# First image's attention: the subtraction of the maximum moves from VectorE to GpSimd in six of seven chunks

### Which function is being tuned?

```python
attn = jnp.einsum('bhnpd,bhnqd->bhnpq', q, k) * scale      # 4x4 windows: 16 x 16 scores per head and window
attn = jax.nn.softmax(attn + bias, axis=-1)                # maximum, subtraction, exp, sum, division
out = jnp.einsum('bhnpq,bhnqd->bhnpd', attn, v)
...
x = x + _L0_conv_ref(_gn(x), ...)
x = x + _L1_conv_ref(_gn(x), L1_conv_weight)
x = x + _L2_conv_ref(_gn(x), L2_conv_W, L2_conv_b)
x = x + _L3_conv_ref(_gn(x), ...)
```

### Which lines change?

GpSimd subtracts the maximum for the twelve halves of the first six chunks (`POOL_SUBS` = 2 x 6); the last two halves stay on VectorE. The maxima go alternately to two buffers, so VectorE may write the next maximum while GpSimd still reads the one before, and waits for the subtraction of two halves back.

```diff
         mx = sb("score_max", [BP, SW * WPX])
+        mx_odd = sb("score_max_odd", [BP, SW * WPX])
...
+        def first_row_max(j):
+            return (mx_odd if j % 2 else mx)[:]
+
+        def first_subtract(eng, j):
+
+            e = first_E(j)
+            top = first_row_max(j).unsqueeze(1).to_broadcast([BP, WPX, SW * WPX])
+            eng.tensor_tensor(e, e, top, ALU.subtract).then_inc(scores_ready, 1)
...
             for T in (P[2], P[3], *S, P[0], P[1]):
                 rows = T.shape[1]
                 if T is P[0]:
+                    for j in range(POOL_SUBS):
+                        if j:
+                            pool.wait_ge(scores_ready, j)
+                        else:
+                            pool.wait_ge(zeroed, n)
+                        pool.wait_ge(first_max_ready, j + 1)
+                        first_subtract(nc.gpsimd, j)
                     pool.wait_ge(first_num_done, WROWS - 1)
...
                     first.inc(nc.vector.tensor_tensor(e4, e4, rel, ALU.add))
                     first.wait()
+                    if j:
+                        dve.wait_ge(first_max_ready, j)
                     first.inc(nc.vector.tensor_tensor(first_max, e[:, 0:8], e[:, 8:16], ALU.max))
...
-                    dve.wait_ge(scores_ready, j)
-                    first.inc(nc.vector.tensor_tensor(mx[:], first_max[:, 0], first_max[:, 1], ALU.max))
-                    first.wait()
-                    nc.vector.tensor_tensor(e, e, mx[:].unsqueeze(1).to_broadcast([BP, WPX, SW * WPX]), ALU.subtract
-                                            ).then_inc(scores_ready, 1)
+                    if j >= 2:
+                        dve.wait_ge(scores_ready, j - 1)
+                    nc.vector.tensor_tensor(first_row_max(j), first_max[:, 0], first_max[:, 1], ALU.max
+                                            ).then_inc(first_max_ready, 1)
+                    if j >= POOL_SUBS:
+                        dve.wait_ge(scores_ready, j)
+                        dve.sem_inc(held, 1)
+                        dve.wait_ge(first_max_ready, j + 1)
+                        first_subtract(nc.vector, j)
...
+POOL_SUBS = SUBS * (WROWS - 1)
```

### What did one profiled run look like?

One profiled execution on the slowest core, in us unless ns is written; L12 is line 12 of the kernel. 1 busy time (PEld: TensorE's weight loads), 2 busy tenths in 40 slices (PEclk: granted clock), 3 DMA queues, 4 the chain that ended last, 5 costly groups with the idle time before them and its releaser, 6 DMA issues.

```text
span 3030.6 us, 84780 instructions
## 1 busy us (share of the span) xinstructions
PE 2764.6 (91%) x39123; PEld 1174.9 (39%) x39123; DVE 2268.4 (75%) x2083; ACT 2050.0 (68%) x2344; POOL 23.5 (1%) x68
## 2 busy tenths in 40 slices
PE   4655899999999999999998999999999999989986
PEld 3642333433333333433333333433344333333333
DVE  8979996989589987989598977989598952341015
ACT  1117876778667776877677876877677874555644
POOL 0000000000000000000000000000000000000000
PEclk9877999999999999999999999999999999999998
DMA  1014667586667767585666766585667775766576
GB/s 65 11 24 57 81 84 100 76 102 103 87 80 94 92 98 102 76 108 87 97 87 87 92 100 94 81 109 87 97 79 100 93 97 76 97 79 95 76 108 180
DMA packets 37554, 267.99 MB, mean 88 GB/s; under 512 B 19280, under 2 KB 19920, under 8 KB 24784
## 3 DMA queue, kind: packets, MB, share of 16 engines
q1 hardware_dynamic: 37008, 261.77, 61.5%
q10 hardware_dynamic: 192, 0.80, 0.2%
HBM read 22.54 MB, written 12.04 MB: 11 GB/s over the span
## 4 chain that ended last, share of the span: by engine, by line
PE 53%; DVE 27%; issue 5%; ACT 5%; DMA 2%; SPq 1%; POOL 0%; POOLq 0%; DVEq 0%
PE conv_banks L891 33%; PE conv_banks L905 14%; DVE scores L1107 3%; DVE score_max L1115 3%; ACT pair L741 3%; DVE scores L1105 3%; DVE half L1092 3%; DVE score_max L1134 3%; DVE scores L1131 3%; DVE softmax_sum L1129 3%; DMA half<-half 2%; DVE half L1081 2%; DVE pair L1092 2%; PE conv_banks L881 2%; PE side_banks L818 1%
## 5 line engine op out<-in xcount | busy, mean ns | idle before, releaser
L741 ACT ACTIVATE pair<-conv_banks,b_cells 32x784 f32<-32x784 f32 x1384 | 1276.7, 922 | 451.1 <-PE conv_banks L905 374.5
L891 PE MATMUL conv_banks<-pair,w_cells 128*32 128x392 f32 x17664 | 1533.7, 496 | 23.6 <-ACT pair L741 14.2
L905 PE MATMUL conv_banks<-half,w_cells 64*32 64x392 f32 x18432 | 873.0, 502 | 81.0 <-ACT pair L741 23.7
L891 PEld LDWEIGHTS conv_banks<-pair,w_cells 128*32 128x32 f32 x17664 | 563.2, 108 | 941.1 <-issue 905.8
L741 ACT ACTIVATE half<-conv_banks,b_cells 32x392 f32<-32x392 f32 (+1 forms) x730 | 487.0, 667 | 184.3 <-PE conv_banks L905 121.8
L905 PEld LDWEIGHTS conv_banks<-half,w_cells 64*32 64x32 f32 x18432 | 328.5, 106 | 587.2 <-issue 555.9
L1092 DVE TENSOR_SCALAR pair<-conv_banks,b_cells 32x784 f32<-32x784 f32 x152 | 157.2, 1034 | 285.8 <-PE conv_banks L905 236.7
L727 ACT ACTIVATE scores<-scores 128x1792 f32<-128x1792 f32 x104 | 176.1, 1699 | 88.1 <-DVE scores L1189 43.5
L1105 DVE TENSOR_TENSOR scores<-qkv 128x1792 f32<-128x1792 f32 x98 | 198.0, 2020 | 27.8 <-ACT qkv L722 27.4
L1092 DVE TENSOR_SCALAR half<-conv_banks,b_cells 32x392 f32<-32x392 f32 (+1 forms) x230 | 151.4, 658 | 84.1 <-PE conv_banks L905 60.2
L1131 DVE TENSOR_TENSOR scores<-scores,qkv 128x1792 f32<-128x1792 f32 x98 | 198.4, 2025 | 3.4
(11 more groups left out here) (110 smaller groups left out, 1045.0 us busy)
## 6 DMA issues: line engine op xcount, KB each, us to landing
pair<-pair SPq DMA_DIRECT2D x384, 391.9 KB, 8.8
half<-half SPq DMA_DIRECT2D x348, 192.4 KB, 5.8
x_block<-in_xa SPq DMA_DIRECT2D x8, 784.0 KB, 9.6
stream<-in_xs SPq DMA_DIRECT2D x8, 784.0 KB, 4.8
x_scratch<-stream SPq DMA_DIRECT2D x7, 784.0 KB, 10.3
pair<-x_scratch SPq DMA_DIRECT2D x7, 784.0 KB, 13.4
out_dram<-pair SPq DMA_DIRECT2D x4, 1120.0 KB, 5.2
half<-half SPq DMA_DIRECT2D x174, 7.1 KB, 5.0
```

What stands on the lines that cost most here:

```text
L741: done = nc.scalar.activation(dst, src, ACT.Relu, bias=b_ap)
L891: done = nc.tensor.matmul(conv_ps[32 * q:32 * q + 32, n + b, 0:QN], w, P[row][:, QG * s + BG * (q // 2):QG * s + BG * (q // 2 + 1), BX * ( ...
L905: done = nc.tensor.matmul(conv_ps[32 * q:32 * q + 32, n + h, 0:QN], w_all[rows, at:at + 32], T[rows, QG * u + BG * (q // 2):QG * u + BG * ...
```

### What were the times without the change?

| | us |
|---|---|
| median of 3 runs | 3026.87 (3025.61 to 3033.72) |
| the profiled execution: time, span | 3032.72, 3030.6 |
| TensorE matmul busy | 2764.6 (91%) |
| VectorE busy | 2268.4 (75%) |
| ScalarE busy | 2050.0 (68%) |
| GpSimd busy | 23.5 (1%) |
| chain that ended last | TensorE 53%, VectorE 27%, ScalarE 5% of the span |

### Did it help?

New time over old: 1.0057, so slower.

The changed kernel takes 3048.53 us (median of 6 runs, 3044.27 to 3057.73), the kernel before on the same chips 3030.18 us (6 runs, 3025.61 to 3035.81): ratio 1.0057, 95% interval 1.0044 to 1.0071, so 13 to 22 us slower. The profiled execution took 3044.71 us with a span of 3042.9 us.

The account below looks back on a forecast made before the run. VectorE was taken to set the pace where the change acts; 3026.87 us plus 14.2 lost minus 1.1 won gave about 3040 us, between 3002 and 3058 in eight cases of ten, with chance 0.62 of slower.

Parts of the forecast that it names:

- VectorE sets the pace: Where the change acts, VectorE is busy 19.33 of 20.00 us, so a microsecond saved or lost there should reach the end.
- The two engines take turns: First six chunks: VectorE's instructions reading two SBUF tensors stand still while GpSimd subtracts; assumed, as no row showed both.
- GpSimd needs about 3.8 us for one subtraction: One half-chunk subtraction of 1792 elements on GpSimd: 3.1 to 4.6 us from memset rows, 3.8 taken.
- Eight halves: Eight of the twelve moved halves: VectorE stands for all of GpSimd's 3.8 us, relieved of 2.02; 14.2 us lost.
- Four second halves: Chunks three to six: reciprocal and product, 2.05 us, run beside GpSimd, leaving 1.75 us wait against 2.02; 1.1 us won.
- The strongest way to the other side: Engines do not hinder each other, 3.8 us hide behind 6.56 us, all 24.2 us go: 3003 us; chance 0.22.

### Why was the prediction right?

The main cause: while GpSimd subtracts, VectorE's instructions with two SBUF inputs (and once a normalisation) have to wait, so a subtraction that took 2.06 us of VectorE's line (the next instruction started 2.25 us after the maximum's start before and 0.19 after) was replaced by a wait of 3.66 us or a little more in eight of the twelve halves and of about 2.07 us in the other four. The kernel went from 3030.18 to 3048.53 us, ratio 1.0057 (1.0044 to 1.0071); forecast were 13 us more, about 3040 us, and slower as the likeliest side. With the change kept but GpSimd clearing the same tiles for 3.24 us in place of subtracting, so that it reads nothing, the kernel took 3003.97 us against 3031.6 us before, 27.6 us less (interval 21 to 32): the hand-over to GpSimd costs little by itself, and the loss comes from the two engines meeting.

- *VectorE sets the pace, so what it wins or loses reaches the end.* Right. The first six of the stage's seven chunks grew by 14.6 us, and the traces stay 12 to 17 us apart from there to the end.
- *The two engines take turns.* Assumed there without a row that shows both engines at work; it is right, and now shown. In the trace of the changed kernel one instruction after each first half's maximum takes 5.68 in place of 2.02 us. With VectorE's bias addition replaced by two reductions with one SBUF input, they ran in 4.08 us with GpSimd at work and without, and the change made the kernel 8.9 us faster than the same edit on the kernel before (3049.29 against 3058.2 us).
- *GpSimd needs about 3.8 us for one subtraction*, worked out from the time per element of two memsets. Measured: 3.97 us where nothing is in its way. Close, but partly by luck: the working guessed two or three passes and took the middle, and 3.97 us is 2.5 times the 1.59 us that one clearing of 128x1792 took in the run where GpSimd only writes.
- *Eight halves, after which VectorE waits for all of GpSimd's subtraction, lose 1.78 us each, 14.2 in all.* Right in kind, a little too high: the waits are 3.66 us (one 3.77, a product of 5.79 us behind the first chunk's second half) and each half was relieved of 2.06 us, so 7 x 1.60 + 1.71 = 12.9 us.
- *Four second halves win, 1.1 us in all, because the reciprocal and the product from PSUM run beside GpSimd.* Those two do run beside it, at 1.55 and 0.39 us. But the weighing behind them takes 5.95 in place of 3.88 us; 2.07 us lost against 2.06 won is nothing, so this step failed in its size: a wait of 1.75 us was forecast. GpSimd's subtraction took 3.97 and not 3.8 us, and it started 0.2 us behind the reciprocal.
- *Not in the sum:* the later exponential. In the second chunk it put off ScalarE's copy of q, k and v, and VectorE waited 2.25 us for it where it had waited 0.55: 1.7 us. Thus 12.9 + 0 + 1.7 = 14.6 us, what the six chunks grew by; forecast were 13.1. That the two lie so close is partly luck: 1.3 us too much in the eight halves nearly makes up for 1.1 us that were not won, and the 1.7 us were not foreseen. The stage's tail added 0.8 us, and the interval of the measured ratio, 13 to 22 us, holds this sum; the forecast one, 13.1, lies just under its lower edge. The medians are 18.4 us apart; no row accounts for the 3 us beyond 15.4, and runs of the changed kernel lie 13 us apart among themselves.
- *The strongest way to the other side, 3003 us if the engines do not hinder each other.* It did not come, but its price was about right: in the run in which GpSimd only writes, the six chunks took 23.4 us less, where 24.2 were forecast. That the time itself, 3003.97 us, agrees so well is partly luck, as the kernel before took 3031.6 us there and not the 3026.87 us of the sum.

The Trainium skill, "SBUF — State Buffer", section "Who interferes with whom", says that a VectorE instruction with two SBUF inputs contends with a GpSimd instruction that reads SBUF and not with one that only writes, and that the one that issues second waits for the first. The traces agree with that: 5.68 us beside a reading GpSimd, 2.02 us beside a writing one, and where VectorE's product was first, GpSimd's record grew to 5.62 us and the product kept its 2.02. The Trainium skill, "GPSIMD Engine Reference", section "3.1 Elementwise — side-by-side cycle accounting", has 4497 ns for an addition of 2048 columns, which as an estimate makes 3.9 us for 1792; the trace has 3.97.

### What carries over to other kernels?

Before work goes from VectorE to GpSimd, look at what VectorE will do in that time, not only at whether GpSimd is idle: beside instructions with two SBUF inputs GpSimd's reading time is VectorE's waiting time, and the move pays only if GpSimd needs less than VectorE did (here 3.97 us against 2.02). In these runs GpSimd's work cost VectorE nothing beside reductions, beside a reciprocal and a product that read PSUM, and where GpSimd only wrote; what then remains is that the result comes later for whoever waits for it (1.7 us here, through ScalarE). In these traces such a wait shows as a longer instruction and not as idle time, so compare the mean of the same instruction between two traces.

### What did the runs show of the hardware that was not expected?

An instruction with one large SBUF input can be held up as well: the normalisation of 224 columns (a tensor_scalar from SBUF to SBUF, with one factor and one offset per partition) took 4.05 us in the changed kernel where GpSimd's subtraction was just beginning its work, and 0.39 us in the kernel before; two reductions of 128x1792 took 4.08 us with GpSimd at work and without. The Trainium skill, "SBUF — State Buffer", section "Who interferes with whom", counts tensor_scalar among the operations that may take the pair of SBUF ports that VectorE shares with GpSimd, and not tensor_reduce on this chip; both rows agree with that. Which of the normalisation's operands made it wait, no run tells apart. And GpSimd's records hold its waiting: the same subtraction is recorded with 3.97, 5.62 or 7.49 us, depending on whether VectorE was at work on nothing in its way, on a product of 2.02 us or on a weighing of 3.88 us.
